# The last block of a graph network keeps its rows on chip, and its second projection shares a block with the next feed-forward's norm

### Which function is being tuned?

```python
# x: 1250 rows of 512, float32. Before this: a tensor-product graph net and an expert layer.
def graph_net(x):                       # four blocks, i = 0..3
    for i in range(4):
        y = cond_layer_norm(x, cond, s1_w[i], s1_b[i], b1_w[i], b1_b[i])
        x = x + sparse_attention(y, src, dst, wq[i], ..., wo[i], bo[i])
        y = cond_layer_norm(x, cond, s2_w[i], s2_b[i], b2_w[i], b2_b[i])
        x = x + relu(y @ m_w1[i] + m_b1[i]) @ m_w2[i] + m_b2[i]
    return x
def feed_forward(x):                    # 512 -> 1408 -> 512, weights rounded to -1, 0, 1 times a scale
    gate, up = x @ quant(w_gate).T, x @ quant(w_up).T
    return (silu(gate) * up) @ quant(w_down).T
x = x + graph_net(layernorm(x))
x = x + feed_forward(layernorm(x))      # quant: per group of 128, scale = mean|w| + 1e-5
```

### Which lines change?

The last block's attention-fed rows stage (`keep=True`) loads all ten tiles of rows into ten buffers of their own and stores none; while it runs, GpSimd adds to each kept tile the rows from before the graph net and the second projection's bias. The stage that only added and stored is gone. The second projection, its addition, the norm, the turning and the first group of weights are in one block with the feed-forward. The norm's centring moves from VectorE to ScalarE. The first rounding ahead of the down products waits for the spans that its tile reads instead of all spans.

```diff
@@ rows_stage @@
+        g = (lambda t: M.kept[t][:]) if keep else ...
+                    if keep:
+                        wide(sp, g(t), g_d[t * P:(t + 1) * P, :], g_in[t])
+                        return
...
+                if keep:
+                    for t in range(2, NT):
+                        load(t)
+                    for t in range(NT):
+                        if t >= 3:
+                            sp.wait_ge(summed, 2 * (t - 2))
+                        wide(sp, M.x[:, t % 3, :], x_d[t * P:(t + 1) * P, :], x_in[t % 3])
...
+                def carry(t):
+                    pool.wait_ge(centered, t + 1)
+                    pool.wait_ge(x_in[t % 3], 32 * (t // 3 + 1))
+                    nc.gpsimd.tensor_tensor(g(t), g(t), M.x[:, t % 3, :], ALU.add).then_inc(summed, 1)
...
+                    nc.gpsimd.tensor_tensor(g(t), g(t), bvo[:, 2, :], ALU.add).then_inc(summed, 1)
...
                         nc.gpsimd.tensor_tensor(g(t), g(t), bias, ALU.add).then_inc(biased, 1)
+                        if keep and t >= 4:
+                            carry(t - 4)
@@ second_graph_net @@
-            rows_stage(nc, T, M, "attn", "mlp", ..., bvo[:, 1, :], bqk, bvo)
+            rows_stage(nc, T, M, "attn", "mlp", ..., bvo[:, 1, :], bqk, bvo, keep=last)
...
-        rows_stage(nc, T, M, "mlp", "final", g_d, x_d, None, None, bvo[:, 2, :], bqk, bvo)
@@ last_rows_and_feed_forward (was ternary_feed_forward): sync @@
-                    if j == 1:
-                        wide(sp, T.X, x_d.rearrange("(t p) d -> p t d", p=P), x_in)
@@ vector @@
+                def sum_rows(t):
+                    dve.wait_ge(src_made, t + 1)
+                    v.tensor_tensor(X(t), T.ps[0:P, source_bank(t), :], X(t), ALU.add).then_inc(summed, 1)
+                    dve.wait_ge(summed, t + 1)
+                    do(v.bn_stats(T.stats[:, t, :], X(t)))
+                    v.bn_aggr(T.mv[:, t, :], T.stats[:, t, :]).then_inc(row, 1)
...
-                measure(0)
-                choose(0)
-                dve.wait_ge(x_in, 32)
-                norm_rows(nc, T.X, T.stats, T.mv, chain)
...
+                for t in range(NT):
+                    sum_rows(t)
+                    if t >= 1:
+                        scales(t - 1)
+                    if t == 1:
+                        measure(0)
+                    if t in (2, 3):
+                        choose(0, range(6 * (t - 2), 6 * (t - 1)))
+                    if t >= 3:
+                        low_y(t - 3)
+                    if t in (6, 7, 8):
+                        low_w(0, (t - 6,))
+                scales(NT - 1)
+                low_y(NT - 3)
+                low_y(NT - 2)
                 measure(1)
+                low_y(NT - 1)
                 choose(1)
...
+                    if j == KF - 1:
+                        low_h(0)
                     gate(NS * j + 2)
-                low_h(0)
@@ tensor @@
+                def src(t):
+                    if t >= 2:
+                        pe.wait_ge(summed, t - 1)
+                    project_rows(nc, T, source_bank(t), M.a, M.h, t * P).then_inc(src_made, 1)
...
+                    if u == 0:
+                        pe.wait_ge(summed, NT - 1)
+                    if j == 0:
+                        pe.wait_ge(y_low, (4, NT, NT)[c])
...
-                turn_w(0)
                 for t in range(NT):
-                    turn_y(t)
-                pe.wait_ge(y_low, NT)
+                    src(t)
+                    if t >= 2:
+                        turn_y(t - 2)
+                    if t == 5:
+                        turn_w(0)
+                turn_y(NT - 2)
                 for j in range(KF):
                     unit(NS * j)
+                    if j == 0:
+                        turn_y(NT - 1)
@@ scalar @@
                 def high_h(t):
-                    act.wait_ge(inner, NU)
+                    act.wait_ge(inner, NU - NS + 1 + last_span(t))
...
                 for t in range(NT):
+                    if t >= 3:
+                        high_y(t - 3)
+                    deviation(t)
+                    if t >= 1:
+                        center(t - 1)
+                    if t == 4:
+                        scale(0)
+                    if t == 6:
+                        high_w(0)
...
                     sigmoid(NS * j + 1)
+                    if j == KF - 1:
+                        high_h(0)
                     sigmoid(NS * j + 2)
```

More of the change, by code:

```diff
@@ L1510, in __init__ @@
         self.first = at("first_rows", 154240, [P, NT, D])
+        kept = [47712 + 2048 * t for t in range(6)] + [105056 + 2048 * t for t in range(4)]
+        self.kept = [at(f"kept_{t}", off, [P, D]) for t, off in enumerate(kept)]
+        self.x = at("x_row", 32032, [P, 3, D])
         self.prob = at("prob", 68192, [P, RING, N])
@@ L1517, in __init__, with rows_stage @@
         self.den = at("den", 153344, [P, RING]); self.rden = at("rden", 153408, [P, RING])
-def rows_stage(nc, T, M, source, sink, g_d, x_d, loads, late, bias, bqk, bvo):
+def rows_stage(nc, T, M, source, sink, g_d, x_d, loads, late, bias, bqk, bvo, keep=False):
     NCH = len(PARTS)
@@ L1532, in rows_stage @@
     with Stage(nc, names) as (cw_in, cw_ready, cw_next, b_in, a_in, w_in, v_in, a_high, a_cut, b_high, b_cut, v_high, v_cut,
-                              k_high, k_cut, g_in0, g_in1, g_in2, g_in3, gst0, gst1, gst2, gst3, x_in0, x_in1,
+                              k_high, k_cut, g_in0, g_in1, g_in2, g_in3, g_in4, g_in5, g_in6, g_in7, g_in8, g_in9,
+                              gst0, gst1, gst2, gst3, x_in0, x_in1, x_in2, bias_in, summed,
                               o_high, o_cut, biased, made, added, step, std_s, scale_s, centered, scaled, row, turned,
                               copied, lowered, unit_made, taken, h_high, h_cut, v_made, v_row, v_top, v_low, spare):
-        g_in, gst, x_in = (g_in0, g_in1, g_in2, g_in3), (gst0, gst1, gst2, gst3), (x_in0, x_in1)
+        gst, x_in = (gst0, gst1, gst2, gst3), (x_in0, x_in1, x_in2)
+        g_in = (g_in0, g_in1, g_in2, g_in3, g_in4, g_in5, g_in6, g_in7, g_in8, g_in9)
+        NG_IN = NT if keep else 4
         cols = lambda t: slice(t * P, (t + 1) * P)
         turn_bank = lambda t: T.ps[:, 4 + t % 2, 0:4 * P].rearrange("p (c n) -> p c n", c=4)
-        norm = sink != "final"
         pe_source = source != "first"
-        g = (lambda t: M.g[:, t % 4, :]) if pe_source else (lambda t: M.first[:, t, :])
+        g = (lambda t: M.kept[t][:]) if keep else (lambda t: M.g[:, t % 4, :]) if pe_source else (lambda t: M.first[:, t, :])
         def units():
@@ L1552, in load @@
                 def load(t):
+                    if keep:
+                        wide(sp, g(t), g_d[t * P:(t + 1) * P, :], g_in[t])
+                        return
                     if t >= 4:
-                        if norm:
-                            sp.wait_ge(centered, t - 3)
+                        sp.wait_ge(centered, t - 3)
                         sp.wait_ge(gst[t % 4], 16 * (t // 4))
                     sp.dma_start(g(t), g_d[t * P:(t + 1) * P, :]).then_inc(g_in[t % 4], 16)
[L1558 to L1562, removed]
                 if pe_source:
@@ L1565, in _ @@
                     load(1)
[L1566 to L1569, removed]
+                loads(sp, cw_in, b_in, w_in, bias_in)
+                if keep:
[5 more added lines that the diff above has]
+                        wide(sp, M.x[:, t % 3, :], x_d[t * P:(t + 1) * P, :], x_in[t % 3])
+                elif pe_source:
+                    for t in range(2, 4):
                         load(t)
@@ L1572, in _ @@
                         sp.wait_ge(added, t + 1)
[L1573 to L1578, removed]
+                        sp.dma_start(g_d[t * P:(t + 1) * P, :], g(t)).then_inc(gst[t % 4], 16)
+                        if t + 4 < NT:
+                            load(t + 4)
+                late(sp, cw_ready, cw_next, made, a_in, unit_made, v_in)
+                if keep:
+                    sp.wait_ge(summed, 2 * NT)
+                elif pe_source:
                     for t in range(NT - 4, NT):
@@ L1597, in _ @@
                             o_lo(t + 1)
[L1598 to L1602, removed]
-                        nc.gpsimd.tensor_tensor(g(t), g(t), bias, ALU.add).then_inc(biased, 1)
+                        if keep:
+                            pool.wait_ge(g_in[t], 32)
+                        else:
+                            pool.wait_ge(g_in[t % 4], 16 * (t // 4 + 1))
+                        nc.gpsimd.tensor_tensor(g(t), g(t), bias, ALU.add).then_inc(biased, 1)
+                        if keep and t >= 4:
+                            carry(t - 4)
+                    if keep:
+                        for t in range(NT - 4, NT):
+                            carry(t)
             @block.tensor
             def _(pe):
-                order = units() if norm else []
+                order = units()
                 def src(t):
@@ L1655, in unit @@
```

(92 more changed lines are left out.)

23 lines of the change are left out of this document (12 added, 11 removed).

### What did one profiled run look like?

The page is one execution under the profiler, slowest core; times in us unless marked ns, Lnnn a source line. Parts: engine busy times, 40 slices in busy tenths (PEclk is TensorE's granted clock), DMA queues, the critical chain, the costliest instruction groups (busy, mean ns, idle before and its releaser), DMA issues. The chain is left out here.

```text
span 3167.0 us, 38923 instructions
## 1 busy us (share of the span) xinstructions
PE 2596.0 (82%) x13585; PEld 2216.3 (70%) x13585; DVE 1887.2 (60%) x3559; ACT 1357.7 (43%) x2706; POOL 1145.4 (36%) x886
## 2 busy tenths in 40 slices
PE   3999999538573499988989988899888899864999
PEld 3777777328463387876878866778767789653997
DVE  2888888633843536765457755367654577615862
ACT  1556555401343235644346643356543466412431
POOL 2888888774613003231012221032310122322420
PEclk9999999759686699999999998999989999885999
DMA  7434443129377311012111022120122110323101
GB/s 242 83 80 76 76 76 73 11 60 287 81 240 221 95 54 44 17 56 91 62 50 48 15 83 93 35 65 17 50 87 73 49 34 16 95 85 84 51 21 33
DMA packets 183064, 246.03 MB, mean 78 GB/s; under 512 B 110269, under 2 KB 118904, under 8 KB 175443
## 3 DMA queue, kind: packets, MB, share of 16 engines
q1 hardware_dynamic: 91312, 196.19, 21.0%
q0 software_dynamic: 91552, 47.27, 7.4%
HBM read 189.90 MB, written 52.95 MB: 77 GB/s over the span
## 5 line engine op out<-in xcount | busy, mean ns | idle before, releaser
L2106 POOL TENSOR_SCALAR prob<-prob,rden,linked 125x1250 f32<-125x1250 f32 x160 | 224.1, 1401 | 946.8 <-DVE rden L2073 946.8
L579 POOL DMA_INDIRECT pairs<-late_cnt,late_idx x160 | 359.8, 2249 | 105.8 <-DMA pairs<-late_cnt,late_idx 53.3
L2024 ACT CAST prob_high<-ps 125x375 fp32r<-125x375 f32 (+1 forms) x480 | 231.3, 504 | 266.5 <-PE ps L1986 266.2
L2065 DVE CUSTOM_DVE_ANT_0 prob<-ps,mask 125x1250 f32<-125x1250 f32 x160 | 233.1, 1457 | 127.1 <-PE ps L1962 114.6
L2078 DVE TENSOR_TENSOR prob_low<-ps,prob_high 125x375 fp32r<-125x375 f32 (+1 forms) x480 | 270.2, 586 | 46.7 <-ACT prob_high L2024 46.7
L538 PE MATMUL ps<-onehot,mhi 125*128 125x512 f32 (+1 forms) x960 | 252.8, 373 | 20.7 <-DVE onehot L426 20.6
L1975 PE MATMUL ps<-ident,prob 125*125 125x125 f32 x1600 | 252.2, 273 | 17.4 <-POOL prob L2106 10.7
L338 POOL DMA_INDIRECT Hg<-h_rows,dsti x160 | 224.8, 1405 | 102.9 <-issue 98.5
L1975 PEld LDWEIGHTS ps<-ident,prob 125*125 125x125 f32 x1600 | 232.4, 187 | 29.8 <-POOL prob L2106 22.9
L538 PE MATMUL ps<-onehot,mlo 125*128 125x512 f32 (+1 forms) x960 | 244.3, 363 | 0.0
L2016 ACT ACTIVATE prob<-prob,top 125x1250 f32<-125x1250 f32 x160 | 214.6, 1341 | 44.2 <-DVE top L2065 36.2
(11 more groups left out here) (405 smaller groups left out, 6130.0 us busy)
## 6 DMA issues: line engine op xcount, KB each, us to landing
mask<-mask_d SPq DMA_DIRECT2D x40, 546.9 KB
g_row<-g_d SPq DMA_DIRECT2D x80, 250.0 KB
g_d<-g_row SPq DMA_DIRECT2D x70, 250.0 KB
sg_wd<-L_ffn_Wd SPq DMA_DIRECT2D x32, 512.0 KB, 6.7
w_ring<-L_ffn_Wd SPq DMA_DIRECT2D x16, 1024.0 KB, 7.5
w_ring<-L_ffn_Wu SPq DMA_DIRECT2D x16, 1024.0 KB, 11.2
pairs<-zeros POOLq DMA_DIRECT2D x18, 625.0 KB, 25.2
keyrow<-keys_d SPq DMA_DIRECT2D x40, 244.1 KB
```

The source lines that it names most:

```text
L579: nc.gpsimd.indirect_dma_start(pairs[a][:, :], bass.IndirectOffsetOnAxis(T.E.late_idx[:, c:c + 1], 0), T.E.late_cnt[:, c:c + 1], None, com ...
L2024: s.copy(M.pt[0][:, n % 3, 0:w], T.ps[0:P, 3 + n % 4, 0:w]).then_inc(high, 1)
L2065: v.tensor_tensor_reduce(M.prob[:, r, :], S(u)[0:P, 0:N], M.mask[:, it % MASKS, :], 1.0, 3.0e38, ALU.add, ALU.min, M.top[:, r:r + 1]).then ...
L2106: nc.gpsimd.tensor_scalar(M.prob[:, r, :], M.prob[:, r, :], M.rden[:, r:r + 1], T.linked[:, it:it + 1], ALU.mult, ALU.mult).then_inc(norme ...
```

### What were the times without the change?

| | value |
|---|---|
| median of three | 3167.38 us |
| profiled execution: its own time | 3168.78 us |
| profiled execution: span | 3167.0 us |
| mean granted clock of TensorE | 0.908 of full speed |
| TensorE products busy | 2596.0 us (82%) |
| VectorE busy | 1887.2 us (60%) |
| ScalarE busy | 1357.7 us (43%) |
| GpSimd busy | 1145.4 us (36%) |

### What happened to the run time?

The kernel now needs 2.8% less time.

The changed kernel took 3078.62 us (median of four, 3076.39 to 3081.01) beside 3166.34 us for the kernel before, also of four: 88 us less by the medians. The ratio is 0.9715, 95% interval 0.9702 to 0.9728, which is 90 us. The profiled execution took 3078.8 us, its span 3077.1 us.

A forecast was written before the change was run, and what follows sets the result against it. Where the change acts, waits for row reloads and the trip through memory were taken to bound the kernel, not arithmetic. Savings of 62.5 (joined pipeline), 8 (stage ahead) and 6 (rounding) sum to 76, giving 3091 us, range 3077 to 3112.

The forecast's parts named there:

- The stage ahead runs at the pace of its reloads: Last attention-fed rows stage: paced by row reloads, 7 us a tile; without them 35 us instead of 43 for six tiles, 8 saved.
- GpSimd's two more additions a tile: Last attention-fed rows stage: they bring GpSimd to about 5.2 us a tile; the range allows for them pacing the stage.
- Projection, norm, turning and first weights as one pipeline: Second projection to second weight transposes: rows stay on chip, 68 us in place of 130.7, 62 to 63 saved.
- 4.8 us a tile: Joined block: a tile's products, turn and the order of VectorE, TensorE and ScalarE, so 48 us.
- the 5 us for the thresholds: Joined block: quantizing the first weight group holds the row chain for about 5 us.
- a tile's products as 3.3 us: Second projection: a tile's three product groups cost about 3 x 1.09 = 3.3 us.
- The 6.7 us for the choice of a group: First weight group in the joined block: its thresholds take VectorE 6.7 us.
- 15 forecast: After the last row: a second weight group starts only then, 15 us to the second transposes.
- Rounding by span: Before the down products: first tile's rounding moves under the last gate products, 4.86 us idle goes, first products speed up; 6 saved.
- Slower if the gate loop ran at half the clock: Gate loop: changed order keeps TensorE at half clock, 150 us of products nearly double, about 3235 us; chance of slower 0.02.

### Why was the prediction right in direction and wrong in size?

The prediction was 3091 us, 76 us less than before, with a range from 3077 to 3112. The time fell by 88 us in the medians and 90 by the ratio: 3078.6 us lies at the low edge of the range, and the ratio applied to the 3166.3 us beside it gives 3076.1, just under it.

The main cause of the gain is that the rows no longer pass through memory between the stages, so that no sum and no norm waits for a store and a reload. The stretch from the first product of the second projection to the first gate product shows it: 120.6 us before, 42.2 after. Four measurements bear on it:

- With norm and turning held back behind all ten sums, adding the store and the reload between sum and norm lengthened that stretch from 47.9 to 74.3 us, by 26.4.
- The last attention-fed stage took 78.6 us with all ten loads ahead, where the kernel before, which loads a tile only behind the store of an earlier one, took 90.6.
- In the old final stage GpSimd waited for a load at every tile, 38.1 us for the nine behind the first, and every sum waited for GpSimd.
- With the row traffic of that stage put back into the joined block, the stretch grew from 42.2 to 80.6 us, by 38.5, and the kernel took 3112.4 us. Not all of this is memory: with GpSimd's additions alone put back it grew by 23.7 (the kernel took 3096.3 us), so stores and reloads account for the other 14.8.

Point by point:

- *The stage ahead runs at the pace of its reloads, 8 us to be saved.* Right in mechanism. Tiles 4 to 9 took 34.6 us, forecast 35, before 43.4. The whole stage gave 11.0 us, because its first tiles and its end were shorter too, by 0.8 and 1.4 us, which is within what profiles of the same code differ by. GpSimd's two more additions a tile, feared as a new pace, cost nothing that can be measured: four profiles with them have 78.0 to 80.6 us for the stage, two without them 78.6 and 79.4.
- *Projection, norm, turning and first weights as one pipeline: 68 us instead of 130.7.* This is the step that failed: its term of 4.8 us a tile, and the 5 us for the thresholds put on top of ten tiles, were too large. They gave 53 us to the first gate product; it took 42.2. From the first to the tenth sum a tile took 4.0 us with the thresholds within. The forecast read a tile's products as 3.3 us, three groups of 1.09; but the groups overlap and start 0.93 us apart, so a tile's products take 2.8 us, and with 0.6 for the turning TensorE needs 3.4. The last three tiles came at that pace on average. The forecast then added waits of three engines in order; but a product needs only the sum two tiles back, and TensorE was idle for no more than 6.2 of the 42.2 us. The 6.7 us for the choice of a group were a span that mostly waited for GpSimd: a choice takes VectorE 0.34 us when the thresholds are there and GpSimd is idle, and all twelve kept it busy for 4.1 us in the changed kernel. The second transposes came 12.6 us behind the first gate product, 15 forecast. Together 54.8 us, 13 less than forecast, and nearly the whole error; the stage ahead gave 3 us more than forecast and the end 1.6 less. Some 1.5 us of the 13 are luck: two other profiles of the same block began at the lower clock and took 43.7 us instead of 42.2.
- *What was not said: how the gain divides.* One would credit the overlap of norm and projection. With the norm held behind all sums, the kernel took 3073.7 us, at a ratio of 0.9719 against 0.9715, so no time that can be measured; by the traces the stretch was 4.2 to 5.7 us longer. The overlap shortens what stands behind the last sum by 13.7 us and delays the last sum by 8.0.
- *Rounding by span: 6 us.* Right in mechanism. The idle time of 4.86 us is gone, and comes back in full when the wait for all spans is put back, which costs 7.7 us by stretches. Between the traces of before and after only 4.4 us of it show in the last two stretches, partly since the second transposes now run at a lower clock (2.82 us instead of 1.55).
- *Slower if the gate loop ran at half the clock.* Did not happen: its 72 products of one group take 13.68 or 13.77 us, before 13.70.

The two big terms do not simply add. Of the 38.5 us with the traffic put back, 9.8 are one wait of the third sum, behind thresholds that GpSimd then had to make between two additions; the old final stage had no thresholds in it. The forecast needed none of this, as it compared the two kernels and not their parts. What remains open is a clean split of the joined stretch into reload, additions and thresholds: each experiment moved two of the three. Not shown either is what moving the centring from VectorE to ScalarE gave: from the first statistics to the first gate product the kernel before took 25.3 us, and with the norm behind all sums, but with the new centring and the first weight group already made, it took 16.9 from the last sum. No run moved the centring back.

### What carries over to other kernels?

Where one engine's idle time is released by a reload that itself waits for a store, the pace of the stage is the time round that loop over the number of tiles in flight, and not the sum of its work. Here it was 13.1 us from one sum over store, reload and additions to the sum two tiles on, so 6.6 us a tile, beside a measured 7.4 on average. Keeping the rows on chip was worth more here than overlapping the stages that follow. For the size of such a pipeline take the busiest engine's own work per tile, from start to start and not from the durations of groups that overlap, and add waits of others only where a dependence closes in less time than the buffers allow. Move an addition to a stage in which its engine is idle: the same 2.6 us a tile on GpSimd cost nothing measurable in one stage, and some 24 us in the next, where it stood among the thresholds.

### What did the runs show of the hardware?

VectorE operations whose inputs both lie in SBUF, the cores' on-chip buffer, slow down beside GpSimd's. These groups (busy us, mean ns) are the same threshold choice on a 128x128 tile: first from the kernel with the full row traffic in the joined block, in which GpSimd was waiting for a load during all but the first of the twelve choices; then in the changed kernel, where GpSimd makes thresholds beside it; then with GpSimd's additions of rows running beside it.

```profile
L2314 DVE SCALAR_TENSOR_TENSOR raw<-raw,qsc,neg 128x128 f32<-128x128 f32 x12 | 3.3, 340 | 0.0
```

```profile
L2291 DVE SCALAR_TENSOR_TENSOR raw<-raw,qsc,neg 128x128 f32<-128x128 f32 x12 | 4.1, 399 | 0.1
```

```profile
L2304 DVE SCALAR_TENSOR_TENSOR raw<-raw,qsc,neg 128x128 f32<-128x128 f32 x12 | 14.0, 1228 | 0.0
```

Of the twelve in the last group, ten overlap a GpSimd addition and take 1.35 to 1.43 us each, close to one such addition (1.26 to 1.33 us), as if each choice waited for one to end; the two behind the last addition take 0.34 us. VectorE's additions from PSUM, the buffer that TensorE writes, into the rows keep 0.69 us in the same stretch, and they have one input in SBUF. By the Trainium skill, page "SBUF — State Buffer", section "SBUF: two separate sides", the two engines share a port pair that is locked for a whole instruction, also against a VectorE operation with two SBUF inputs when GpSimd reads SBUF. The traces agree, with 1228 against 340 ns, and with the PSUM additions that are spared.

Store and reload of 2.56 MB between two steps cost 27.8 us from the end of the last sum. After the last store had taken 3.9 us, the first nine loads needed 10 us only to be issued, the first four at 0.25 to 0.34 us each and from the sixth on 1.8 to 2.0 us each, as if the queue were held back behind earlier loads; the tenth landed 13.8 us after its issue began. That is 107 GB/s over the ten loads, where slices of the changed kernel's page reach 290 GB/s.
